# A fused fp32 decoder layer: the same calls in another order on four engines

**Trace summary.** One profiled execution on the slowest core, in us unless ns is written; L12 is line 12 of the kernel. 1 busy time (PEld: TensorE's weight loads), 2 busy tenths in 40 slices (PEclk: granted clock), 3 DMA queues, 4 the chain that ended last, 5 costly groups with the idle time before them and its releaser, 6 DMA issues.

```text
span 169.0 us, 3149 instructions
## 1 busy us (share of the span) xinstructions
PE 154.5 (91%) x1116; PEld 118.4 (70%) x1121; DVE 140.6 (83%) x250; ACT 103.6 (61%) x186; POOL 50.8 (30%) x62
## 2 busy tenths in 40 slices
PE   0798999999999997899966999999999999999992
PEld 0737865569898556779844767777887778887861
DVE  3887899999873799997788857999888894999972
ACT  3123285530453374648778877895997699899641
POOL 7489999000000398401552030030514000000000
PEclk9999999999956999999999999999999999999999
DMA  5999000000000000000000028400000004831102
GB/s 152 370 300 407 22 4 0 6 4 0 0 0 0 0 6 0 0 0 4 0 0 2 2 62 275 168 0 0 2 4 0 0 0 127 272 108 31 31 0 62
DMA packets 5233, 10.23 MB, mean 61 GB/s; under 512 B 627, under 2 KB 2287, under 8 KB 4962
## 3 DMA queue, kind: packets, MB, share of 16 engines
q1 hardware_dynamic: 4902, 9.74, 17.5%
q10 hardware_dynamic: 316, 0.29, 0.6%
HBM read 9.47 MB, written 0.56 MB: 59 GB/s over the span
## 4 chain that ended last, share of the span: by engine, by line
PE 69%; DVE 16%; issue 5%; ACT 3%; DMA 2%; POOL 2%; POOLq 1%; DVEq 0%; ACTq 0%
PE ps L1530 63%; PE ps L1814 3%; DVE room L1173 2%; DMA x_sb<-in_x 2%; DVE xf_lo L1297 1%; DVE room L1180 1%; PE ps L1594 1%; DVE st L1076 1%; POOLq L94 1%; DVE room L1358 1%; POOL rstd L582 1%; POOL rstd L580 1%; DVE xcT L1210 1%; DVE room L1070 1%; PE ps L1728 1%
## 5 line engine op out<-in xcount | busy, mean ns | idle before, releaser
L886 ACT ACTIVATE room<-ps,consts_sb 128x512 f32<-128x512 f32 x36 | 23.1, 680 | 1.3 <-PE ps L1530 0.7
L1370 DVE TENSOR_TENSOR low<-room,high 128x1024 fp32r<-128x1024 f32 (+1 forms) x20 | 22.1, 1112 | 2.2 <-ACT high L902 1.9
L902 ACT ACTIVATE high<-room 128x1024 fp32r<-128x1024 f32 (+1 forms) x20 | 19.1, 969 | 3.8 <-DVE room L1358 3.0
L580 POOL TENSOR_SCALAR rstd<-mv 128x1 f32<-128x1 f32 (+4 forms) x13 | 5.5, 425 | 45.0 <-DVE mv L1281 31.2
L1530 PE MATMUL ps<-xf_hi,w_hi 128*128 128x512 f32 x36 | 16.2, 449 | 0.1
L1530 PE MATMUL ps<-xf_lo,w_hi 128*128 128x512 f32 x36 | 14.4, 401 | 1.7 <-DVE xf_lo L1297 1.7
L592 POOL TENSOR_SCALAR xn<-x_sb,mv,rstd 128x128 f32<-128x128 f32 x8 | 15.7, 1974 | 0.0
L582 POOL TENSOR_TENSOR rstd<-rstd,minus_half 128x1 f32<-128x1 f32 (+4 forms) x18 | 14.7, 817 | 1.9
L1358 DVE TENSOR_TENSOR room<-room,gates 128x1024 f32<-128x1024 f32 (+1 forms) x13 | 14.7, 1136 | 0.7 <-ACT room L886 0.7
L1530 PE MATMUL ps<-high,w_hi 128*128 128x512 f32 x36 | 14.6, 407 | 0.0
L1530 PE MATMUL ps<-low,w_hi 128*128 128x512 f32 x36 | 14.3, 397 | 0.0
(11 more groups left out here) (211 smaller groups left out, 376.7 us busy)
## 6 DMA issues: line engine op xcount, KB each, us to landing
gates<-gate_rows SPq DMA_DIRECT2D x12, 256.0 KB, 5.7
moe_w_sb<-in_moe_w SPq DMA_DIRECT2D x2, 1152.0 KB, 11.7
ffn_hids<-gate_rows SPq DMA_DIRECT2D x4, 256.0 KB, 4.1
pr<-in_ctx SPq DMA_DIRECT2D x1, 576.0 KB, 6.3
out<-acc SPq DMA_DIRECT2D x8, 64.0 KB, 1.6
ffn_hids<-in_bias SPq DMA_DIRECT2D x1, 434.7 KB
late_sb<-in_late SPq DMA_DIRECT2D x1, 404.0 KB, 10.8
x_sb<-in_x SPq DMA_DIRECT2D x1, 320.0 KB, 3.8
```

Of the source, the lines that this page charges most:

```text
L580: step(pool.tensor_scalar(dst, src, scale, eps, ALU.mult, ALU.add))
L886: act.activation(hidden_at(q), ps[:, z_bank(q), :], ACT.Gelu, bias=cols_sb[:, i:i + 1]).then_inc(moe_h_ready, 1)
L902: act.activation(split_part(high, h, e, a, z), hidden_part(h, e, a, z), ACT.Copy).then_inc(high_ready, 1)
L1370: dve.tensor_tensor(split_part(low, h, e, a, z), hidden_part(h, e, a, z), split_part(high, h, e, a, z).bitcast(F32), ALU.subtract).then_in ...
```

**Old kernel.**

- time, median of 2 runs: 171.05 us (170.45 to 171.64)
- the profiled execution: its time / span: 170.76 / 169.0 us
- busy: TensorE matmul, VectorE, ScalarE, GpSimd: 154.5, 140.6, 103.6, 50.8 us
- chain that ended last, share of the span: PE 69%, DVE 16%, issue 5%, ACT 3%, DMA 2%, POOL 2%

**Reference program.**

```python
def reference(x, ctx_1024, ...):
    x = x + _L0_attn_ref(_layernorm(x), ...)     # windowed attention and a feed-forward layer
    x = x + _L0_xattn_ref(ctx_1024, _layernorm(x), Wq)   # causal attention, 1024 x 1024
    x = x + _L0_ffn_ref(_layernorm(x), ...)      # router, shared expert + top 2 of 8 experts
    return x

def _L0_attn_ref(x, ...):
    residual = x
    xi = rmsnorm(x @ down_w + down_b, norm1_w)   # 128 -> 64 channels
    x1, x2 = (xi[..., :DIM_BR], xi[..., DIM_BR:])
    o1 = _branch(x1, WS[0], ...)                 # windows of 10, 8 heads of 4, shift 5
    o2 = _branch(x2, WS[1], ...)                 # windows of 20, shift 10
    x = residual + jnp.concatenate([o1, o2], axis=-1) @ up_w + up_b
    h = rmsnorm(x, norm2_w)
    return x + _gelu(h @ ffn_w1 + ffn_b1) @ ffn_w2 + ffn_b2
```

**Change tried.** Four call lists are permuted. No call is added or removed, and no function is touched; lines shown with - and + are the same calls at other places. The parts that matter most, cut:

```diff
 (GpSimd)
+            clear()
             rstd0_pow(0)
-            clear()
...
+            narrow()
             xn_tiles()
...
-            narrow()
...
+            rstd2_pow(1, 0)
             xs_add(1, 0)
-            rstd2_pow(1, 0)
 (ScalarE)
-            half_copy()
             downc_copy()
             bias_split()
+            half_copy()
+            wqc_copy()
             window_cols(0, 0)
+            w1_high()
+            qkv_copy(0, 0)
             qkv_copy(1, 0)
...
             ffn_gelu(0, 1, 0)
+            w2_high()
             ffn_gelu(0, 0, 1)
             ffn_gelu(0, 1, 1)
...
-            w2_high()
+            xp_squares(1, 0)
             xf_high(0, 0)
 (VectorE)
+            w1_low(0)
+            window_product(0, 0)
+            window_pairs(0, 0)
             window_product(1, 0)
             window_pairs(1, 0)
-            window_product(0, 0)
-            w1_low(0)
-            window_pairs(0, 0)
...
+            xp_add(1, 0)
             x2_tile(3)
             x2_norm(2)
             x2_moments(3)
-            xc_add(1)
             x2_norm(3)
-            xp_add(1, 0)
-            w2_low(0)
             xf_low(0, 0)
...
             moe_low(1, 8, 0)
+            x3_tiles(0, 0, 4)
             moe_low(1, 8, 1)
 (TensorE)
+            idle_first(4)
             centre()
             xi_rows(0)
             xi_rows(1)
-            idle_first(4)
+            query_centre()
+            idle_narrow(1)
+            idle_first(1)
+            idle_first(1)
             idle_narrow(1)
             idle_narrow(1)
-            idle_first(1)
+            keys(1)
+            channels(0, 0)
             channels(1, 0)
...
+            qkv_rows(1, 1, 10)
+            value_sum(0, 0)
+            value_sum(1, 0)
             scores_side(1)
             idle_keyed(1)
-            idle_keyed(1)
-            qkv_rows(1, 1, 10)
             scores_side(0)
-            qkv_rows(0, 1, 0, 5)
-            value_sum(0, 0)
-            value_sum(1, 0)
-            qkv_rows(0, 1, 5)
-            v_rows()
             out_columns(1, 0)
             out_columns(0, 0)
             out_project(1, 0)
+            idle_scored(1)
             out_project(0, 0)
+            v_rows()
...
             values(2)
-            out_project(1, 1)
-            out_columns(0, 1)
+            to_tokens(1)
             values(3)
...
             router_logits(0)
+            h_columns(1, 0)
             hidden(0, 0, 0)
             hidden(0, 0, 1)
-            h_columns(1, 0)
```

More of the change, by code:

```diff
@@ L907, in y_copy @@
                 act.activation(x1T[h][:, a * P:z * P], ps[:, 2 + h, a * P:z * P], ACT.Copy).then_inc(y_ready, z - a)
-            half_copy()
             downc_copy()
             bias_split()
+            half_copy()
+            wqc_copy()
             window_cols(0, 0)
+            w1_high()
+            qkv_copy(0, 0)
             qkv_copy(1, 0)
+            window_cols(1, 1)
+            pu_copy()
             window_cols(0, 1)
[L918 to L923, removed]
             window_exp(0, 0)
             k_copy()
+            window_exp(1, 0)
             qkv_copy(1, 1)
-            g_copy()
+            qkv_copy(0, 1)
             ox_copy(1, 0)
-            qkv_copy(0, 1)
             ox_copy(0, 0)
             ot_copy(1, 0)
-            v_copy()
+            g_copy()
             ot_copy(0, 0)
             xc20_copy(0)
+            v_copy()
             xp_squares(0, 0)
@@ L938, in _ @@
             hT_copy(0, 0)
+            ffn_gelu(0, 0, 0)
             hT_copy(0, 1)
-            ffn_gelu(0, 0, 0)
             ffn_gelu(0, 1, 0)
+            w2_high()
             ffn_gelu(0, 0, 1)
             ffn_gelu(0, 1, 1)
+            window_exp(0, 1)
             x1T_copy(0, 0)
-            window_exp(0, 1)
+            softmax(0)
+            ox_copy(1, 1)
+            softmax(1)
             x1T_copy(0, 1)
-            softmax(0)
-            softmax(1)
             pT_copy(1)
+            ox_copy(0, 1)
+            ot_copy(1, 1)
             softmax(2)
-            ox_copy(1, 1)
+            ot_copy(0, 1)
             softmax(3)
-            ot_copy(1, 1)
+            xc20_copy(1)
             pT_copy(3)
-            ox_copy(0, 1)
-            ot_copy(0, 1)
-            xc20_copy(1)
-            w2_high()
+            xp_squares(1, 0)
             xf_high(0, 0)
@@ L962, in _ @@
             xf_high(0, 1)
-            xp_squares(1, 0)
             router_exp(0)
+            hT_copy(1, 0)
             moe_gelu(0, 0, 0)
+            ffn_gelu(1, 0, 0)
+            b2_high()
+            ffn_gelu(1, 1, 0)
+            wT_copy(0)
+            moe_high(0, 0, 0)
             moe_gelu(0, 0, 1)
-            hT_copy(1, 0)
-            b2_high()
             moe_gelu(0, 1, 0)
-            ffn_gelu(1, 0, 0)
-            ffn_gelu(1, 1, 0)
-            moe_high(0, 0, 0)
+            x1T_copy(1, 0)
             moe_high(0, 0, 1)
             moe_gelu(0, 1, 1)
-            wT_copy(0)
+            moe_gelu(0, 2, 0)
             w_split(0)
-            moe_gelu(0, 2, 0)
-            x1T_copy(1, 0)
             moe_gelu(0, 2, 1)
+            softmax(4)
             moe_gelu(0, 3, 0)
-            softmax(4)
-            moe_high(0, 1)
+            moe_gelu(0, 3, 1)
             pT_copy(4)
             softmax(5)
-            moe_gelu(0, 3, 1)
+            moe_high(0, 1)
+            moe_high(0, 2)
+            pT_copy(5)
+            softmax(6)
             moe_gelu(0, 4, 0)
-            pT_copy(5)
             moe_gelu(0, 4, 1)
-            softmax(6)
-            moe_high(0, 2)
             moe_high(0, 3)
@@ L997, in _ @@
             moe_high(0, 4)
+            moe_gelu(0, 6, 0)
             moe_high(0, 5)
-            moe_gelu(0, 6, 0)
             moe_gelu(0, 6, 1)
-            xf_high(1, 0)
             moe_gelu(0, 7, 0)
@@ L1004, in _ @@
             xfT_copy(1, 0)
+            xf_high(1, 0)
             moe_high(0, 6)
             xfT_copy(1, 1)
+            xf_high(1, 1)
             moe_gelu(0, 8, 0)
-            xf_high(1, 1)
+            router_exp(1)
             moe_gelu(0, 8, 1)
-            router_exp(1)
+            gelu_table()
             moe_high(0, 7)
+            wT_copy(1)
+            moe_high(0, 8)
             moe_gelu(1, 0, 0)
-            moe_high(0, 8)
-            wT_copy(1)
             moe_gelu(1, 0, 1)
@@ L1416, in _ @@
             xp_add(0, 1)
+            xp_norm(0, 0)
             window_scores(1, 1)
-            xp_norm(0, 0)
             xp_norm(0, 1)
+            window_scores(0, 1)
             window_weighted(1, 1)
@@ L1422, in _ @@
             x1_moments(0, 0)
-            x1_moments(0, 1)
[L1424 to L1429, removed]
+            window_weighted(0, 1)
+            row_max(0)
+            value_add(0, 1)
+            window_values(1, 1)
+            row_max(1)
+            pT_copy(0)
+            x1_moments(0, 1)
+            w2_low(0)
+            window_values(0, 1)
+            x2_tile(0)
             row_max(2)
-            window_values(1, 1)
-            x2_tile(0)
             row_max(3)
+            x2_moments(0)
             x2_tile(1)
+            x2_moments(1)
+            x2_norm(0)
             pT_copy(2)
-            x2_moments(0)
-            window_values(0, 1)
+            x2_norm(1)
+            xc_add(1)
             x2_tile(2)
-            x2_norm(0)
-            x2_moments(1)
             x2_moments(2)
-            x2_norm(1)
+            xp_add(1, 0)
             x2_tile(3)
@@ L1463, in _ @@
             row_max(5)
-            moe_low(0, 1)
[L1465 to L1470, removed]
+            moe_gate(0, 2)
+            moe_gate(0, 3)
+            b2_low()
+            x2_tile(4)
+            pT_copy(5)
+            row_max(6)
+            moe_low(0, 1)
             x2_moments(4)
+            x2_tile(5)
+            pT_copy(6)
+            row_max(7)
+            x2_norm(4)
             moe_gate(0, 4)
-            x2_tile(5)
-            x2_norm(4)
-            pT_copy(6)
             moe_low(0, 2)
-            row_max(7)
+            moe_low(0, 3)
             x2_moments(5)
-            moe_low(0, 3)
+            pT_copy(7)
             x2_tile(6)
-            pT_copy(7)
-            x2_norm(5)
             x2_moments(6)
             moe_gate(0, 5)
-            x2_norm(6)
+            x2_norm(5)
             moe_low(0, 4)
             x2_tile(7)
+            x2_norm(6)
             x2_moments(7)
@@ L1490, in _ @@
             moe_low(0, 5)
+            xf_low(1, 0)
             x2_norm(7)
-            xf_low(1, 0)
             moe_gate(0, 7)
             moe_low(0, 6)
+            router_logits(1)
             xf_low(1, 1)
+            router(1)
             moe_gate(0, 8)
-            router_logits(1)
-            router(1)
             moe_low(0, 7)
@@ L1921, in _ @@
             xi_rows(1)
-            idle_first(4)
+            query_centre()
+            idle_narrow(1)
+            idle_first(1)
+            idle_first(1)
             idle_narrow(1)
```

(129 more changed lines are left out.)

47 lines of the change are left out of this document (18 added, 29 removed).

**Forecast.** The prediction took TensorE to bound the kernel, its matmuls filling 14.50 of 14.50 us in the experts' second half. It summed 171.0 + 1 (start) - 2 (clock) - 2 (junction) to 168.0 us, range 164.5 to 172.5.

**After the run.** New time over old: 1.064, so slower.

The kernel with the new order takes 181.56 us (median of 11, 179.62 to 183.99), the kernel before 170.83 us (median of 10). The ratio is 1.064, with a 95% interval of 1.057 to 1.071: slower. Executions of one kernel differ by some per cent with the clock granted to TensorE, and every ratio here compares only those within 1.5% of their kernel's fastest.

The account below looks back on a forecast made before the run.

Parts of the forecast that it names:

- +1 for the start: Start of the kernel: channels come about 1.7 us later, only some 1 us reaching the end of the first window values.
- −2 for the clock: 43.60 to 53.30 us, granted clock averaging 0.69: full clock would save up to 3.0 us; counted as 2 us gained.
- −2 at the junction to the experts: 84.80 to 92.80 us: `w2_high` and `w2_low` move to stretches with room, second half's chain starts earlier; 2 us gained.
- the width-10-first order: Front, window branches: taking the width-10 branch first was expected to be otherwise neutral, with no time of its own.
- start about 1.7 us later: Front, TensorE: `keys(1)` before the channels waits for `wqc_copy` behind `bias_split`, so first channels come about 1.7 us later.
- its way to the other side, at 174 us: Front: late start unabsorbed (+1.7), new clock dip while old stays (2 to 3 us), junction gives 1; slower by over 2%: 0.12.

**Why the prediction was wrong.**

The forecast was 168.0 us (164.5 to 172.5), by +1 for the start, −2 for the clock and −2 at the junction to the experts; the kernel takes 181.56 us against 170.83.

The main cause is new waits in the chain from the window projections to the feed-forward output of half 0, the first half of the tokens. Where TensorE's clock was granted in full for a whole execution, the old order had a span of 166.9 to 167.0 us and the new one, with 44 matmuls of zeros added, 175.1. At a granted clock of 0.95 one execution of the old order had a span of 171.7 us and five of the new one, at 0.952, had 177.8 to 178.9. So 6 to 8 of the 10.8 us between the mean spans come from the order itself. The profiles place them. VectorE's sum of the two window branches' outputs (the joined windows) starts at 59.6 instead of 53.3 us. The step from there to the transposes of x1, behind the feed-forward layer, takes 19.2 instead of 15.1. TensorE stands idle for 2.4 us instead of 0.4 between the first channels and that sum, and for 3.4 instead of 1.3 in the step behind it. The 6.3 us of the front are the less certain number, for another execution with the same front calls had the sum at 55.8. The lower clock adds to the waits: the mean granted clock falls from 0.978 to 0.946, and some 4 us are an estimate for it, read from how the spans of single executions go with their clock.

The steps of the forecast that failed are two terms put at nothing: the width-10-first order of the front, called neutral, and the calls of the feed-forward layer, which it did not look at. With the front put back alone 4.8 of 10.7 us were back; with the feed-forward calls put back alone their stage was 2.8 us shorter. The gains that it counted, 2 us for the clock and 2 at the experts, did not come either.

Point by point:

- *The first transposes of the window input (the channels) start about 1.7 us later, behind the keys product and the bias copy.* The mechanism is right, and the size too where the bias comes at the same time: with only three calls (the query-weight product, its copy and the second keys product) moved in the old order the channels started at 14.81 instead of 13.15 us. In the profile of the new order they started at 17.2. There ScalarE's copy of the attention bias, which waits for its load, began 1.4 us later (13.22 instead of 11.78), and the keys product took 1.83 us up to the channels instead of 0.93.
- *Only 1 us of it reaches the end of the window values.* With these three calls alone put back in the new order, the sum of the windows came at 57.4 us, which lies between 55.8 and 59.6, the two values that the new front showed with its own calls. The kernel took 180.91 us, a ratio to the old one of 1.062 (1.051 to 1.073), against 1.064. So this wait is not what makes the change slow.
- *The width-10-first order is otherwise neutral.* This step failed. With all calls of the front put back in the old order the kernel took 176.75 us instead of 181.56, so the front carries about half of the loss, and its late start alone shows no gain when put back. The large width-20 product of VectorE began at 25.39 us, where it had begun at 18.22. ScalarE copied the projection weights ahead of the window columns (33.08) that the width-20 scores need, and ahead of the exponentials. VectorE then stood for 1.57 and 1.76 us in a stretch where it had had no such gap. With the copy of the columns put forward, and the three calls and the feed-forward calls (below) put back, the second of these waits fell to 0.99 us but a new one of 1.25 us came ahead of it. The kernel took 177.78 us, a ratio of 1.046, the same as with the feed-forward calls alone. So no single wait is shown to be the front's loss.
- *The half clock behind the window values goes, for 2 us.* It did go: the products there ran at 1.00. Its size was right as well: an execution with the old front at the full clock throughout had the sum of the windows at 50.7 instead of 53.3 us. The sum of the forecast left out that other stretches could fall. In the profile the half clock came at about 22 to 29, 43 to 50, 73 to 77 and 97 to 104 us. The two later ones stand behind idle TensorE time; with 44 matmuls of zeros added, in the gaps and between the narrow projections, 60 to 100 us ran at the full clock and the two early ones stayed. The forecast named a fall of the clock in the front as its way to the other side, at 174 us. It counted one more dip there, beside the late start of 1.7 us, and no other wait.
- *The step from the causal attention to the experts gives 2 us, since the split of the second expert weights moves to a stretch with room.* The split itself had room: behind it ScalarE waited 0.70 us for TensorE. The gain did not come. From the first expert input to the last token transpose the profile shows 84.0 us instead of 81.3, with TensorE's idle time nearly unchanged (3.5 against 3.3) and its busy time 2.5 us longer. With the zeros added and the full clock in this stretch the stage took 82.2 us. So 1.9 of the 2.7 go with the clock, and the wait taken away (1.69 us for the low half of the input) was replaced by others: 1.02 us for the last expert input tile and 0.60 us for the second half's feed-forward input.
- *The feed-forward calls, which the forecast did not look at.* ScalarE's second copy of the feed-forward layer's input moved behind the table load (1.28 us) and the first Gelu, and an output product was put ahead of a hidden product on TensorE. TensorE waited 1.93 us, its clock fell behind that, and all that follows went 4.1 us back. With these calls put back in the new order the step fell from 19.2 to 16.4 us in two kernels, and the kernel with this alone took 179.42 us, a ratio of 1.046 (1.030 to 1.061). That interval still overlaps the 1.057 to 1.071 of the whole change; with the front's calls put back too it no longer does (1.038 to 1.054).

With only the front in the old order the ratio was 1.041 (1.033 to 1.050): about half of the loss lies in the front and half behind it. Still open is which moves make the loss of the front, since neither the moved keys nor the late window columns, put back, show a gain in the time, and how the remaining time of the new order splits over the rest of its moves.

**What to carry to other kernels.**

A permutation of call lists is free only where each engine's next call is ready; before such a change, walk every engine's list in its new order and ask of each call what it waits for and who stands behind it, above all where one long or late thing (a load from memory, a table load, a batch of copies) is put ahead of a short call that another engine needs. A dip of TensorE's clock that an order removes may come back elsewhere; look at every stretch of the clock row that the new order touches, not at the one dip. When the time of one kernel spreads by 2%, compare stages between starts of the same calls and executions at the same granted clock, and look first at how far two executions of the same calls lie apart: here 3.8 us at the end of the front, and at most 0.3 us in the stage behind it.

**What the runs showed of the hardware.**

- The granted clock is no fixed property of the kernel: 14 executions of the old order had means from 0.95 to 1.00, with spans from 171.7 to 166.9 us. The Trainium skill ("TensorE: Matmul & The Clock Gate", Part 1) says that the moment of a change varies from run to run. The runs agree, and vary by more: two of the 14 show no low clock at all.
- With only the front put back to the old order, a half-clock stretch lay at 17 to 25 us, and in the profile of the old kernel, with the same calls up to there, at 46 to 54. With the new order only behind the first router, the same front ran at 1.00 throughout. So the same calls can fall at either place or not at all.
- With matmuls of zeros in the gaps the clock stayed at 1.00 from 60 to 100 us. From 38 to 52 us, where they stood between narrow projections and ahead of sums of 200 columns, TensorE was busy for 14.00 of 14.00 us in the same execution, and the granted clock was 0.63.
- At 11.37 us in the new kernel five matmuls of zeros took 2.34 us, about 0.43 us apart, where later ones at the full clock are about 0.22 apart, although the records grant 1.00 there. The keys product right behind them took 1.83 us up to the next call, and 0.93 us in an execution of the old order with the same product moved there. So the first part of the trace can run at the lower speed without a record of it.
- TensorE was busy for 1.17 of 3.00 us at 69 to 72 in the new kernel, and the clock fell behind it. It was busy for 1.31 of 3.00 us at 87 to 90 in the old one, and the clock stayed at 1.00.
